# Image gates and attention projections as fp32 products on row halves, and a rebuilt attention schedule

**Profiler page.** How to read it: one execution, slowest core, us unless ns; L and a number is a source line. 1 busy time by engine, 2 the same in 40 slices (tenths; PEclk the granted TensorE clock), 3 DMA queues, 4 the chain that set the end, 5 groups by cost and what they waited for, 6 DMA issues and landing times.

```text
span 3342.9 us, 57886 instructions
## 1 busy us (share of the span) xinstructions
PE 2634.7 (79%) x16247; PEld 1826.1 (55%) x16247; DVE 2510.0 (75%) x5937; ACT 1632.3 (49%) x3561; POOL 1615.1 (48%) x1255
## 2 busy tenths in 40 slices
PE   4998989989989898578777778777882487788785
PEld 3655656656656565367666767666772233333332
DVE  4766667667677677469999999999985387777775
ACT  2554545545555455334433334333331477677764
POOL 1001000010010100124888888888878677777777
PEclk9999989989899899778877777778775799999987
DMA  2222212212222122100111111111101111111110
GB/s 63 75 77 57 73 56 77 78 55 76 61 71 74 55 80 71 50 11 21 34 42 46 32 28 27 38 36 25 24 16 30 25 37 41 52 38 38 51 30 16
DMA packets 199719, 157.58 MB, mean 47 GB/s; under 512 B 104529, under 2 KB 177944, under 8 KB 199593
## 3 DMA queue, kind: packets, MB, share of 16 engines
q1 hardware_dynamic: 162281, 139.66, 15.2%
q0 software_dynamic: 37312, 16.67, 2.7%
HBM read 95.73 MB, written 74.37 MB: 51 GB/s over the span
## 4 chain that ended last, share of the span: by engine, by line
issue 34%; POOL 24%; PE 21%; DVE 14%; DMA 4%; ACT 2%; POOLq 1%; SPq 0%; DVEq 0%; ACTq 0%
PE PS L526 18%; POOL slots_scratch L1056 13%; DMA out<-OE,IDX 3%; POOL out L1104 3%; POOL rr L1066 3%; DVE TS L1155 2%; PE PS L595 2%; POOL rr L1089 1%; POOL XR L1081 1%; POOL strs L1037 1%; DVE QT L1561 1%; DVE QT L1558 1%; DVE QT L1560 1%; DVE QT L1555 1%; DVE QT L1551 1%
## 5 line engine op out<-in xcount | busy, mean ns | idle before, releaser
L1104 POOL DMA_INDIRECT out<-OE,IDX x512 | 535.8, 1046 | 174.9 <-issue 137.5
L1056 POOL DMA_INDIRECT slots_scratch<-ROW,SLOT x432 | 552.0, 1278 | 129.4 <-issue 125.8
L1046 POOL COPY XB<-XNt 77x64 f32 x96 | 49.6, 517 | 743.9 <-PE PS L526 719.3
L863 ACT ACTIVATE S<-PS,b2c 128x448 f32<-128x448 f32 (+1 forms) x560 | 318.3, 627 | 52.3 <-PE PS L526 45.1
L1037 POOL TENSOR_TENSOR strs<-st,halfneg 77x16 f32<-77x16 f32 x13 | 39.7, 3055 | 502.8 <-DVE st L1131 502.8
L526 PE MATMUL PS<-HE,W2E 128*64 128x504 f32 x512 | 272.6, 660 | 0.4 <-ACT HE L863 0.4
L1155 DVE SCALAR_TENSOR_TENSOR TS<-S,PA 128x448 f32<-128x448 f32 x448 | 265.1, 612 | 9.1 <-ACT S L863 4.9
L863 ACT ACTIVATE QE<-QS 119x256 f32<-119x256 f32 x224 | 91.9, 410 | 366.2 <-DVE QS L1338 365.9
L526 PE MATMUL PS<-TS,w3c 128*64 128x224 f32 (+1 forms) x2240 | 256.0, 362 | 8.4 <-DVE TS L1155 8.4
L526 PE MATMUL PS<-HS,w2h 128*128 128x448 f32 (+1 forms) x560 | 241.3, 431 | 2.5 <-DVE HS L1173 2.5
L526 PE MATMUL PS<-PA,w1c 128*64 128x224 f32 (+1 forms) x1792 | 220.2, 366 | 5.7 <-DVE XS L1280 3.5
(11 more groups left out here) (232 smaller groups left out, 7066.7 us busy)
## 6 DMA issues: line engine op xcount, KB each, us to landing
PA<-in_x_pad SPq DMA_DIRECT2D x224, 145.0 KB, 2.9
PB<-in_x_pad SPq DMA_DIRECT2D x224, 116.0 KB, 2.7
R<-slots_scratch SPq DMA_DIRECT2D x129, 133.9 KB
slots_scratch<-zeros SPq DMA_DIRECT2D x96, 178.5 KB, 2.3
X<-h_scratch SPq DMA_DIRECT2D x16, 803.2 KB
out<-ROW SPq DMA_DIRECT2D x16, 803.2 KB
h_scratch<-OT SPq DMA_DIRECT2D x112, 112.0 KB, 2.0
out<-OE,IDX POOLq DMA_INDIRECT x512, 2.2
```

Source lines behind the costliest of these rows:

```text
L863: return nc.scalar.activation(o, i, f, **kw)
L1046: gp.tensor_copy(XB[q][:, :], XNt[:, bass.ds(k * 4 + q, 1), :].rearrange("p o c -> p (o c)"))
L1056: gp.indirect_dma_start(out=slots_d[:, :], out_offset=bass.IndirectOffsetOnAxis(ap=SLOT[par][:, j:j + 1], axis=0), in_=ROW[par][:, j, :], ...
L1104: gp.indirect_dma_start(out=out_rows, out_offset=bass.IndirectOffsetOnAxis(ap=IDX[q][:, k4:k4 + 1], axis=0), in_=OE[q][:, k4, :], in_offse ...
```

**Starting point.**

| what | us |
|---|---|
| time, median of 3 runs (lowest to highest) | 3347.47 (3343.52 to 3356.23) |
| profiled execution, its time | 3344.72 |
| profiled execution, its span | 3342.9 |
| PE busy in the span | 2634.7 (79%) |
| DVE busy in the span | 2510.0 (75%) |
| ACT busy in the span | 1632.3 (49%) |
| POOL busy in the span | 1615.1 (48%) |
| attention: POOL's first residual pass (L1081), 12 of them in 1600 to 2400 us | 37.2, mean 3.096 |
| attention: POOL's second residual pass (L1085), 12 of them | 46.4, mean 3.865 |
| attention: powers at L1073 and L1089, 12 of each | means 4.672 and 4.690 |
| image: VectorE's split of a tile's H (L1168, then twice L1173) | means 0.268 and 0.387 |
| attention: VectorE's reduction of a two-chunk group (L1331), 119x256 | mean 0.415 |
| attention: VectorE's gate scaling of a group (L1328), 119x16 | mean 0.170 |
| attention: VectorE's mask of XN (L1410), 119x1728 int32 | mean 1.093 |

**Task.**

```python
def token_branch(x, W1, b1, W2, b2, W3, b3):
    t = unfold3x3(x)                                  # (B, HW, 576)
    h1 = relu(t @ W1 + b1)                            # 64 wide
    s = sigmoid(h1 @ W2 + b2)                         # 576 wide: the gate
    return (t * s) @ W3 + b3

def attention(x, ...):                                # x = layernorm(h), without weights; 4 heads of 32
    xn = rmsnorm(x, g_pre)
    q, k, v = split(xn @ w_qkv)                       # 3 x 128 wide
    k = concat(mem_k, k);  v = concat(mem_v, v)       # 4 memory tokens
    q = softmax(q, over the 32 of a head) * SCALE
    k = softmax(k, over all tokens)
    context = k^T v                                   # per head, 32 x 32
    out = rmsnorm((q context) @ w_out + b_out, g_out)
    return out + x

h = concat(token_branch(x), text_transformer(x_txt))  # (B, 3213, 64)
h = h + attention(layernorm(h))
h = h + moe(layernorm(h))                             # 8 experts, top 1, capacity, scatter to slots
```

**Patch.** In the image stage the split of H and of the gate weights is gone. A gate product is now two fp32 products of 64 rows and 224 columns, one for each half of the tokens, on rows 0 to 63 and 64 to 127; two PSUM banks hold a pair, and one tanh on ScalarE reads both. In the attention stage a group has four chunks (7 groups a batch). XN is plain fp32, two chunks side by side, so that one transpose serves two chunks and a chunk lies on one half of the rows; queries, keys and values are fp32 products on these halves, in three steps whose pairs alternate between the halves; keys and values have one PSUM bank each, where before there were two for both. The routing weights are applied once a batch. The powers of the first norm become three Newton steps on VectorE; the residual and the squares of the last norm become 27 small ScalarE operations each; the output bias is added to the context matrix once a batch, the output weight is multiplied in while PSUM is read, and one more column of the output product gives the mean. The order of the pieces over the groups changes with this.

```diff
...
-                pe.wait_ge(z["h_hi"], i + 1)
-                pe.wait_ge(z["h_lo"], i + 1)
+                pe.wait_ge(z["relu_done"], i + 1)
             def gates(i, c0=0, c1=NCH):
                 for c in range(c0, c1):
-                    if c >= 3:
-                        pe.wait_ge(z["tanh_done"], NCH * i + c - 2)
+                    if c >= 4:
+                        wait_first(z["tanh_done"], NCH * i + c - 2)
                     m = C if c == NCH - 1 else P
-                    for n, w in enumerate((w2h, w2l)):
-                        last = mm(PS[0:m, 1 + c % 3, 0:TT], parts(w[:, c, 0:m]), parts(HS[:, :]), start=(n == 0),
-                                  stop=(n == 1))
+                    bank, o = gate_place(c)
+                    for half in range(2):
+                        rows = slice(C * half, C * half + C)
+                        last = mm(PS[0:m, bank + half, o:o + HALF], w2c[rows, c, 0:m], H1[rows, :])
                     last.then_inc(z["gate_mm"], 1)
...
             def project(b, par, g):
                 G = NG * b + g
+                u = (par + g) % 2
+                if not first(G, 1):
+                    pe.wait_ge(z["q_ek"], G)
+                    pe.wait_ge(z["q_v"], G)
                 if not first(G, 2):
-                    pe.wait_ge(z["q_v"], G - 1)
                     pe.wait_ge(z["q_sub"], G - 1)
-                n = len(chunks(g))
-                mm(PS[0:CP, 2 + g % 2, 0:2 * HID * n].rearrange("p (n c) -> p n c", n=n),
-                   parts(ONER[:, :]), parts(NKR[par][:, :]).unsqueeze(1).to_broadcast([P, n, 2 * HID]), stop=False)
-                for j in chunks(g):
-                    x, s = parts(XNT[par][:, CP * j:CP * j + CP]), j % 2
-                    for n, w in enumerate((WH, WL)):
-                        mm(PS[0:CP, g % 2, QW * s:QW * s + QW], x, parts(w[:, 0:QW]), start=(n == 0), stop=(n == 1))
-                        last = mm(PS[0:CP, 2 + g % 2, 2 * HID * s:2 * HID * s + 2 * HID], x,
-                                  parts(w[:, QW:QW + 2 * HID]), start=False, stop=(n == 1 and j == chunks(g)[-1]))
+                js = chunks(g)
+                mm(PS[0:CP, 2, 0:HID * len(js)].rearrange("p (n c) -> p n c", n=len(js)), parts(ONER[:, :]),
+                   parts(NKR[par][:, :]).unsqueeze(1).to_broadcast([P, len(js), HID]), stop=False)
+                for step, parts_of in enumerate(((0, 2), (1, 0), (2, 1))):
+                    if step:
+                        pe.wait_ge(z["q_st"], 4 * G + 2 * step)
+                    for j in js:
+                        half, part = j % 2, parts_of[j % 2]
+                        p, rows, o = j // 2, slice(C * half, C * half + C), HID * (j % 4)
+                        x = XNT[par][rows, CP * p:CP * p + CP]
+                        if part == 0:
+                            last = mm(PS[0:CP, u, o:o + HID], x, WQ[rows, 0:HID])
+                        elif part == 1:
+                            last = mm(PS[0:CP, 2, o:o + HID], x, WQ[rows, QW:QW + HID], start=False,
+                                      stop=(step == 2 and j >= js[-1] - 1))
+                        else:
+                            last = mm(PS[0:CP, 3, o:o + HID], x, WQ[rows, QW + HID:QW + 2 * HID])
+                        if step < 2 and j >= js[-1] - 1:
+                            last.then_inc(z["q_st"], 1)
                 last.then_inc(z["q_mm"], 1)
...
+            def gate_x(par):
+                for p in range(NP):
+                    mm(PS[0:CP, CTX, XO + 2 * E * p:XO + 2 * E * p + 2 * E], XNT[par][:, CP * p:CP * p + CP],
+                       G2[:, :, :].rearrange("p a e -> p (a e)"), start=False, stop=False)
...
             def keys(b, par, n):
-                if 0 < n < 6:
-                    pe.wait_ge(z["f_kmx"], 7 * b + n)
-                pe.wait_ge(z["f_trc"], 7 * b + n + 1)
-                o = min(KW * n, N - KW)
-                x = parts(XNT[par][:, o:o + KW])
-                bank = TA if n == 6 else TB
-                mm(PS[:, bank, 0:KW], parts(WH[:, QW:QW + HID]), x, stop=False)
-                mm(PS[:, bank, 0:KW], parts(WL[:, QW:QW + HID]), x, start=False).then_inc(z["f_km"], 1)
+                pe.wait_ge(z["f_trc"], TURNS * b + n + 1)
+                if n:
+                    pe.wait_ge(z["f_kmx"], TURNS * b + n)
+                o = KW * n
+                w = min(KW, NP * CP - o)
+                for half, bank in ((0, TB), (1, TA)):
+                    rows = slice(C * half, C * half + C)
+                    last = mm(PS[:, bank, 0:w], WQ[rows, QW:QW + HID], XNT[par][rows, o:o + w])
+                last.then_inc(z["f_km"], 1)
...
+            def outputs(b, par, r):
+                pe.wait_ge(z["q_trc"], NG * (b - 1) + round_of(r)[-1] // 4 + 1)
+                if r == 0:
+                    pe.wait_ge(z["p_mc"], b)
+                else:
+                    pe.wait_ge(z["p_yb"], 4 * (b - 1) + r)
+                for j in round_of(r):
+                    last = mm(PS[0:CP, TA, CX * (j % YP):CX * (j % YP) + CX], QT[1 - par][:, CP * j:CP * j + CP], MM[:, :])
+                last.then_inc(z["p_y"], 1)
...
-                    fn(S[0:m, c, :], PS[0:m, 1 + c % 3, 0:TT], ACT.Tanh, bias=b2c[0:m, c:c + 1], scale=0.5
-                       ).then_inc(z["tanh_done"], 1)
-            def upper(i):
-                act.wait_ge(z["h_up"], i + 1)
-                for half in range(2):
-                    last = fn(parts(HS[0:C, HALF * half:HALF * half + HALF]), HU[C * half:C * half + C, :], ACT.Copy)
-                last.then_inc(z["h_hi"], 1)
+                    bank, o = gate_place(c)
+                    fn(S[0:m, c, :].rearrange("p (a f) -> p a f", a=2), PS[0:m, bank:bank + 2, o:o + HALF], ACT.Tanh,
+                       bias=b2c[0:m, c:c + 1], scale=0.5).then_inc(z["tanh_done"], 1)
...
+            def square_y(b, r):
+                n = len(round_of(r))
+                act.wait_ge(z["p_y"], 4 * (b - 1) + r + 1)
+                y = PS[0:CP, TA, 0:CX * n].rearrange("p (j c) -> p j c", c=CX)
+                fn(SQ2[:, YP * r:YP * r + n, :], y[:, :, 0:C], ACT.Square).then_inc(z["p_ysq"], 1)
+            def square_h2(par, j0, j1):
+                for j in range(j0, j1):
+                    last = fn(SQ3[:, j, :], ROW[par][:, j, 0:C], ACT.Square, bias=ms[:, j:j + 1], accum_out=vv3[:, j:j + 1])
+                last.then_inc(z["p_v2s"], 1)
+            def residual(b, par, j0, j1):
+                for j in range(j0, j1):
+                    last = fn(XR[par][:, j, :], X[par][:, j, :], ACT.Identity, bias=XS_[par][:, 1, j:j + 1],
+                              scale=XS_[par][:, 0, j:j + 1])
+                if j1 == CH:
+                    last.then_inc(z["f_xr"], 1)
...
-                        fn(EK[g % 2][:, 0:n, :], kv[:, :, 0:HID], ACT.Exp).then_inc(z["q_ek"], 1)
-                        fn(V[g % 2][:, 0:n, 0:HID], kv[:, :, HID:2 * HID], ACT.Copy).then_inc(z["q_v"], 1)
...
-                    pool.wait_ge(z["f_var"], b + 2)
-                    for first_col, done in ((CH, z["f_pow"]), (0, z["f_pw1"])):
-                        cols = slice(first_col, first_col + CH)
-                        gp.tensor_tensor(rr[:, cols], vv[:, cols], halfneg[0:CP, 0:CH], ALU.pow).then_inc(done, 1)
...
-                    gp.tensor_tensor(XR[1 - par][:, :, :], XC[:, :, :],
-                                     rr[:, 0:CH].unsqueeze(2).to_broadcast([CP, CH, C]), ALU.mult
-                                     ).then_inc(z["f_xin"], 1)
-                    pool.wait_ge(z["f_xin"], b + 2)
-                    gp.tensor_tensor(XR[1 - par][:, :, :], XR[1 - par][:, :, :], X[1 - par][:, :, :], ALU.add
-                                     ).then_inc(z["f_xr"], 1)
...
-            EARLY, MOST = 5, 21
+            EARLY, MOST = 3, 21
...
-            def hidden_parts(i):
-                dve.wait_ge(z["relu_done"], i + 1)
-                ve.tensor_scalar(HU[:, :].bitcast(I32), H1[:, :].bitcast(I32), UPPER, None, ALU.bitwise_and
-                                 ).then_inc(z["h_up"], 1)
-                dve.wait_ge(z["h_up"], i + 1)
-                for half in range(2):
-                    rows = slice(C * half, C * half + C)
-                    last = ve.tensor_tensor(parts(HS[C:P, HALF * half:HALF * half + HALF]), H1[rows, :], HU[rows, :],
-                                            ALU.subtract)
-                last.then_inc(z["h_lo"], 1)
...
+            def max_keys(b, n):
+                w = min(KW, NP * CP - KW * n)
+                dve.wait_ge(z["f_km"], TURNS * b + n + 1)
+                ve.reduce_max(KM[:, n:n + 1], PS[:, TA:TB + 1, 0:w], mybir.AxisListType.XY).then_inc(z["f_kmx"], 1)
+            def take_y(b, r):
+                n = len(round_of(r))
+                dve.wait_ge(z["p_ysq"], 4 * (b - 1) + r + 1)
+                ve.tensor_tensor(Y[:, YP * r:YP * r + n, :], PS[0:CP, TA, 0:CX * n].rearrange("p (j c) -> p j c", c=CX),
```

(120 more changed lines are left out.)

367 lines of the change are left out of this document (150 added, 217 removed).

**After the run.** Slower: a run takes 15.4% more time than it did.

| kernel | us, median | against before |
|---|---|---|
| before (13 runs, in the last comparison) | 3350.2 | 1 |
| after (4 runs; before then 3351.85) | 3865.9 | 1.154 [1.150, 1.158] |

The change makes the kernel 514 us slower, where 337 us less was forecast. The page of after shows GpSimd and VectorE idle for more than half of the time, and a low TensorE clock, from about slice 15 to slice 32, the attention stage.

The account below looks back on a forecast made before the run. TensorE was taken to set the pace in the image stage and GpSimd in attention. From 3347 us, less 170 (image) and 175 (attention), came 3002, stated as 3010 us; range 2900 to 3150 us.

Parts of the forecast that it names:

- attention was summed engine by engine: Attention stage: GpSimd sets the pace at 55.5 us a batch, 11 us less in each of 16 batches, 175 us.
- GpSimd 53 us, VectorE 45, ScalarE 40: Attention, per batch: GpSimd's floor near 53 us, VectorE from 61 to about 45, ScalarE from 26 to about 40.
- 2 to 3 us of new waits: Attention, per batch: waits added to GpSimd's floor near 53 us, giving 55.5 us.
- VectorE's own terms: Attention, per batch: minus five 1.95 us passes, 1.1 mask, 2 gate scaling, about 5 fixed; plus some 5: 61 to 45.
- the stall by the single banks: Attention: single key and value banks with ScalarE's extra work stall each group; part of the 3400 us slower case, chance 0.04.
- 170 us said: Image stage: 1.5 us less in each of 112 tiles, 170 us, after text attention and coupled waits keep some.
- 436 + 397 ns for a gate product in the old form: Image stage, TensorE: cost of each of five gate products per tile, about 4.1 us a tile.
- The row halves do overlap: Image stage, TensorE: if row halves overlap, a chunk costs about 0.4 us and a tile gives back 2 us.
- 4.1 us a tile: Image stage, TensorE: about 4.1 us for the five old gate products of a tile.

**Why the prediction was wrong.**

The kernel took 3865.9 us, 514 us more than before, where 3010 us (2900 to 3150) and faster with a chance of 0.94 had been said.

**The main cause.** In the attention stage keys and values got one bank each of PSUM, where TensorE puts its products, instead of two in turn, and ScalarE empties them at the start of the next turn of the loop over groups, behind a query copy that needs the transposes at the end of TensorE's turn, and behind up to 14 small squares or 7 residual operations. TensorE's next projection must wait for that. The two engines work by turns: TensorE waited 109 us in 700 us of attention for the key exp, where it had waited 8 us for ScalarE's copy of the values before. With ScalarE's exp and copy merely issued earlier, the same work took 3516.5 us, 349 of the 514 us; with only the wait of single banks put into the kernel before, and no work added, that kernel went from 3350 to 3601 us.

**The step that failed: attention was summed engine by engine.** The prediction took the busy time of each engine in a batch, gave GpSimd 53 us, VectorE 45, ScalarE 40, and let the largest set the pace, with "2 to 3 us of new waits": 55.5 us a batch. Measured was a period of 101.6 us. The single sums were not far off: busy times of 40 us on GpSimd (48 with the time between scatters), 50 on VectorE, 38 on ScalarE, by 276.94, 343.98 and 258.69 us in 700 us. (VectorE's own terms, 61 - 9.8 - 1.1 - 2 - 5 + 5, give 48 and not 45.) But TensorE had no term at all, and the new waits were not 2 to 3 us: TensorE idles 33 us a batch, against 14 before. The prediction had named the stall by the single banks among the ways to be slower, but put all of them together at 3400 us and a chance of 0.04. Read from the diff it could have been priced: which instruction stands ahead of the exp on ScalarE, and what does that one wait for.

**The low clock took the other part.** In attention TensorE is busy 54.1 us a batch before and 68.4 after (555.43 and 471.45 us of 700, periods 68.2 and 101.6). Times the granted clock, 0.77 and 0.62, that is 42 us in both: by this reckoning the work hardly changed, and it ran slower. Of the 33.4 us that a batch lost, 19 are more idle time and 14 the same work at a lower clock. Issuing the key exp earlier brought the clock to 0.70 and the busy time to 58.9 us (41 us times clock); the single-bank wait alone, in the kernel before, brought the clock from 0.77 to 0.65. So the low clock came with the waits. How much it costs without the idle time was not isolated: short products put into the gaps left it at 0.64, and the kernel took 3893.8 us. The Trainium skill, Perfetto Trace Analysis, Matmuls, says that independent groups should rotate through PSUM banks so that emptying one overlaps the next products. The runs here agree: the wait alone, without any other change, cost 250 us.

**Image stage: 170 us said, 11 us measured** (0.996 [0.994, 0.998] for the kernel before with the new image stage alone). The prediction took 436 + 397 ns for a gate product in the old form, once with the upper and once with the lower part of the weight. Those are record lengths, and neighbouring records overlap. The timeline of before shows the starts:

```profile
522.44 0.45 PE L526 MATMUL PS<-HS,w2h 128*128 128x448 f32 x1
522.74 0.36 PE L526 MATMUL PS<-HS,w2l 128*128 128x448 f32 x1
522.94 0.37 PE L526 MATMUL PS<-HS,w2h 128*128 128x448 f32 x1
523.14 0.37 PE L526 MATMUL PS<-HS,w2l 128*128 128x448 f32 x1
```

Behind the first, one starts every 0.20 us, so a chunk of 128 gate channels costs 0.41 us. After, 16 records (two for each fp32 product), four chunks, take 1.78 us, 0.45 us a chunk:

```profile
530.00 1.78 PE L534 MATMUL PS<-H,w2c 64*128 64x224 f32 x16
```

The row halves do overlap, and 0.4 us was about right for the new form; the old form cost the same. Taken as a union, so that overlap counts once, all gate products of 100 to 1400 us cover 294.0 us before and 296.5 us after. The mis-sized term is the old one, 4.1 us a tile: by the starts it is 2.0 us, and 2.75 us by the union over 107 tiles. The stage is TensorE's (97.87 of 100 us busy after), so VectorE's and ScalarE's relief brought little.

**What remains.** With the key exp earlier and the routing sum of TensorE behind one more projection the kernel is still 142 us above the one before (3492 us). In its trace TensorE waits 125 us in 700 us for four results of VectorE (routing counts, two forms of the key maximum, attention output), each the end of a chain there. But the kernel before waits for VectorE too, 130 us in 700 us by the same view, so these waits are not the rest as they stand. By the batch, 77.9 against 68.2 us, the rest is 5 us more idle time of TensorE (19.1 against 14.1) and 4.6 us more busy time at a clock of 0.71 against 0.77. This is read from the traces, not shown by a run: moving the routing sum took only about 25 us.

**What to carry to other kernels.**

When a buffer between two engines goes from two to one, write down both engines' orders and follow the ring of waits around: the period is at least the sum of what stands in the ring, however idle the engines are on average. Take ScalarE's emptying of a bank out of the place behind work that itself waits for TensorE; here that order alone was worth 349 us. And cost back-to-back products by the distance of their starts, or by the union over all groups, never by the length of a record.

**What the runs showed of the hardware.**

- The granted clock of TensorE in the attention stage stood at 0.77, 0.70, 0.65 and 0.62 with 79, 74, 72 and 67% busy, in the kernel before, in the changed kernel with the key exp issued earlier, in the kernel before with the single-bank wait, and in the changed kernel; at the low level of 1.2 GHz (granted 0.50) a group's projections (24 records) took 3.82 us in the changed kernel.
- 44 products of 36 columns a batch, placed in the gaps of the changed kernel, came with a busy share of 75% instead of 67% and a clock of 0.64 instead of 0.62.
- Row halves overlap, long products more than short ones. At the low clock, four fp32 products of 119 rows and 129 columns took 2.07 us, 0.52 us each, and twelve of 64 rows and 128 columns on alternating halves 3.82 us, 0.32 us each. A pair of 64 rows and 224 columns took 0.45 us at nearly the full clock, no more than one such product alone by an estimate from that 0.52 us (x 224 / 129, and half of it at twice the clock). For the projections the change brought no gain: 0.95 us a chunk, against 0.83 us for the split form before, both at the low clock.
- A ScalarE operation on 119x64 with bias and scale from memory takes 0.43 us by its record, and seven in a row 2.42 us, so they start 0.33 us apart ((2.42 - 0.43) / 6). The Trainium skill, ScalarE: Activation LUTs, What ACT_TABLE_LOAD costs, gives 186 ns, 0.833 ns an element, 93 ns for each such operand and 93 ns of overlap, so an estimate of 425 ns for one and 332 ns from start to start; the trace agrees, with 428 ns and 0.33 us.
